# Attention output stored as two halves, and feed-forward blocks that project one chunk earlier

**Trace summary.** How to read it: one execution, slowest core, us unless ns; L and a number is a source line. 1 busy time by engine, 2 the same in 40 slices (tenths; PEclk the granted TensorE clock), 3 DMA queues, 4 the chain that set the end, 5 groups by cost and what they waited for, 6 DMA issues and landing times. The chain is left out here.

```text
span 2168.1 us, 30320 instructions
## 1 busy us (share of the span) xinstructions
PE 1858.1 (86%) x9562; PEld 1194.0 (55%) x9562; DVE 1225.0 (57%) x2616; ACT 913.2 (42%) x1774; POOL 798.0 (37%) x716
## 2 busy tenths in 40 slices
PE   7999997988889899999999517878897979797987
PEld 6787875433344344444444115656675757575765
DVE  6556675655565577776677105555455545555563
ACT  3132331344444455555555304444444444444454
POOL 3000001222221223332333204656565656565665
PEclk9899997798998899999999759999898989998998
DMA  7465558244443254434332110010101010101000
GB/s 266 149 236 186 207 185 224 61 99 99 98 88 83 73 115 100 98 89 105 79 81 49 64 72 15 6 59 6 61 6 59 6 58 8 59 6 59 5 20 20
DMA packets 130685, 182.07 MB, mean 84 GB/s; under 512 B 12098, under 2 KB 62274, under 8 KB 130126
## 3 DMA queue, kind: packets, MB, share of 16 engines
q1 hardware_dynamic: 130510, 179.96, 29.4%
HBM read 109.13 MB, written 70.27 MB: 83 GB/s over the span
## 5 line engine op out<-in xcount | busy, mean ns | idle before, releaser
L1111 ACT ACTIVATE probsT<-ps_st 128x512 f32<-128x512 f32 (+3 forms) x768 | 351.1, 489 | 392.8 <-PE ps_st L991 387.4
L1517 PE MATMUL bank<-h_part,guT 128*128 128x512 f32 x1408 | 400.6, 407 | 26.6 <-ACT acc L1601 11.2
L1725 DVE SCALAR_TENSOR_TENSOR acc<-bank,gsc,acc 128x512 f32<-128x512 f32 x352 | 263.8, 749 | 264.2 <-ACT acc L1601 181.7
L1001 PE MATMUL ps_s<-kstack,qstack 96*128 96x512 f32 (+1 forms) x768 | 317.6, 447 | 27.2 <-DMA kstack<-k_hi 13.4
L1526 PE MATMUL ps_y<-dnT,act_part 128*128 128x512 f32 x1056 | 312.9, 410 | 21.5 <-POOL act_part L1440 10.8
L1517 PEld LDWEIGHTS bank<-h_part,guT 128*128 128x128 f32 x1408 | 267.9, 193 | 109.3 <-ACT acc L1601 18.5
L1134 DVE CUSTOM_DVE_ANT_0 ps_s<-ps_s,lower 128x384 f32<-128x384 f32 (+3 forms) x512 | 245.2, 510 | 140.1 <-PE ps_s L1001 135.0
L1447 POOL TENSOR_TENSOR acc<-acc,second 128x512 f32<-128x512 f32 x176 | 231.6, 1322 | 207.6 <-DVE acc L1725 205.9
L991 PE MATMUL ps_st<-qstack,kstack 98*128 98x512 f32 (+2 forms) x768 | 272.2, 374 | 40.0 <-DMA qstack<-cT 40.0
L1001 PEld LDWEIGHTS ps_s<-kstack,qstack 96*128 96x128 f32 x768 | 147.3, 203 | 285.7 <-DVE mx L1134 111.8
L1137 DVE TENSOR_REDUCE mx<-ps_s 128x1 f32<-128x512 f32 x256 | 170.6, 686 | 133.6 <-PE ps_s L1001 133.4
(11 more groups left out here) (133 smaller groups left out, 2025.3 us busy)
## 6 DMA issues: line engine op xcount, KB each, us to landing
qstack<-q_hi SPq DMA_DIRECT2D x64, 256.0 KB, 4.5
kstack<-k_hi SPq DMA_DIRECT2D x64, 256.0 KB, 5.8
xh<-in_L_attn_x_dram SPq DMA_DIRECT2D x32, 256.0 KB, 4.1
q_hi<-qk_out SPq DMA_DIRECT2D x32, 256.0 KB, 2.1
q_lo<-qk_out SPq DMA_DIRECT2D x32, 256.0 KB, 2.4
k_hi<-qk_out SPq DMA_DIRECT2D x32, 256.0 KB, 2.0
k_lo<-qk_out SPq DMA_DIRECT2D x32, 256.0 KB, 2.3
v_rows<-v_out SPq DMA_DIRECT2D x32, 256.0 KB, 2.0
```

The costliest lines, as they stand in the source:

```text
L1001: ins = pe.matmul(ps_s[u % 2][:, a * width:(a + 1) * width], qstack[m % 2][0:STACK_K, h, i * P:(i + 1) * P], kstack[m % 2][0:STACK_K, h, f ...
L1111: act.activation(probsT[blk % RING][:, h, at:HALF], ps_st[u % RING][:, at:HALF], ACT.Exp).then_inc(exp_done, 1)
L1517: ins = pe.matmul(span.bank(unit)[:], guT[:, g, o:o + P], h_part[y][:, g, :], start=(y == 0), stop=(y == 1))
L1725: dve.scalar_tensor_tensor(out=a, in0=span.bank(unit)[:], scalar=gsc[:, o:o + 1], in1=a, op0=ALU.mult, op1=ALU.add).then_inc(dve_freed, 1)
```

**Old kernel.**

| what | before |
|---|---|
| time, median | 2168.63 us |
| profiled execution, its own time / span | 2169.81 us / 2168.1 us |
| busy PE / DVE / ACT / POOL | 86% / 57% / 42% / 37% |
| mean granted clock of PE | 0.925 |
| PE busy, attention, each 100 us from 740 to 1140 us | 96.6 to 96.9 us |
| PE busy, 1240 to 1340 us (start of the last stage) | 35.8 us |
| PE busy, 1546 to 1652 us (a block of the last stage) | 91.8 us of 106 |
| PE waits in attention for the rows of maxima (L991) | 40.0 us, 5 times |
| wait of PE for the weights dnT ahead of L1499 | 72.5 us |
| output store, load of x, load of attention, to landing (1630 to 1690 us) | 4.6, 5.6, 4.4 us |
| end of the last addition of a block's output (DVE L1739) | 1659.83 us |
| the next block's first chunk: landed; projected by PE from | 1671.5; 1673.68 us |
| first scaling (DVE L1733) of that block starts | 1650.68 us |
| PE's first down product behind it starts | 1651.47 us |

**Task.**

```python
# x (4, 1024, 512), 16 heads of 32; mod = silu(c) @ wmod gives sa, ca, ga, sb, cb, gb per batch
ga, gb = clamped_away_from_zero(ga), clamped_away_from_zero(gb)      # |g| >= 0.25
h = layernorm(x) * (1 + ca) + sa
q, k, v = h @ Wq, h @ Wk, h @ Wv                                     # by head
scores = einsum('bthd,bshd->bhts', q, k) * tril(ones(T, T))          # masked scores are 0, not -inf
out = einsum('bhts,bshd->bthd', softmax(scores / sqrt(T)), v)
x = x + ga * (out @ Wo)
h = layernorm(x) * (1 + cb) + sb
gate, up = split(h @ dequant_fp4(gate_up).T)                         # 512 -> 2 x 1408
y = (silu(gate) * up) @ dequant_fp4(down).T                          # 1408 -> 512
x = x + gb * y / sqrt(mean(y * y) + 1e-6)
```

**Change tried.** Attention writes its output in two halves: POOL scales it, ACT rounds the scaled output into a high half (high_attention), POOL subtracts it for the low half (low_attention), and both are stored. So the last stage loads the halves straight into attn_part, with no rounding (attention_high) or subtraction (split) of its own; a buffer is loaded again once the residual of the chunk two before is done. Several small works of attention move to later blocks. In the last stage the projections move from windows 4 to 7 to windows 3 to 6 and the normalisation from 9 and 10 to 8 and 9; loads of x and stores of the output go by 128 rows with a semaphore for each chunk; the transposes go in the order 0, 2, 1, 3; two of the four squares and the root move from window 0 to window 1. Buffers and semaphores are declared to fit.

```diff
     dnT_dram = [nc.dram_tensor(f"dnT_{s}", (P, IC, D), F32).ap() for s in ("hi", "lo")]
-    attnT_dram = nc.dram_tensor("attnT", (NG, P, NTOK), F32).ap()
+    attnT_dram = [nc.dram_tensor(f"attnT_{s}", (NG, P, NTOK), F32).ap() for s in ("hi", "lo")]
...
-            MISC = {0: ("max", 1), 1: ("weight", 1), 5: ("max", 0), 6: ("weight", 0), 7: ("behind", 1), 9: ("behind", 0)}
+            MISC = {0: ("max", 1), 1: ("weight", 1), 5: ("max", 0), 8: ("weight", 0), 9: ("behind", 1), 10: ("behind", 0)}
             MISC_AT = {k: i for i, k in enumerate(MISC.values())}
...
                     sp.wait_ge(attn_done, 2 * n + half + 1)
-                    sp.dma_start(attnT_dram[g, :, b * T + half * HALF:b * T + (half + 1) * HALF], attn[:, half, :]).then_inc(attn_stored[half], DMA)
+                    for s, part in enumerate((total, rest)):
+                        sp.dma_start(attnT_dram[s][g, :, b * T + half * HALF:b * T + (half + 1) * HALF], part[half][:]).then_inc(attn_stored[half], DMA)
...
                     pool.wait_ge(misc_read, misc_no(n, ("weight", 1)) + 1 if half else misc_no(n - 1, ("behind", 0)) + 1)
-                    wait(pool, attn_done, 2 * (n - 1) + half + 1)
+                    wait(pool, attn_stored[half], n * 2 * DMA)
                     pool.tensor_scalar(e0[:], e0[:], 1.0, None, ALU.min).then_inc(e0_capped, 1)
...
                     pool.wait_ge(inv_done, 2 * n + half + 1)
-                    pool.tensor_tensor(attn[:, half, :], attn[:, half, :], total[half][:], ALU.mult).then_inc(attn_done, 1)
+                    pool.tensor_tensor(attn[:, half, :], attn[:, half, :], total[half][:], ALU.mult).then_inc(attn_scaled, 1)
+
+                def low_attention(n, half):
+
+
+                    pool.wait_ge(attn_high, 2 * n + half + 1)
+                    pool.tensor_tensor(rest[half][:].bitcast(F32R), attn[:, half, :], total[half][:], ALU.subtract).then_inc(attn_done, 1)
...
                             finish(n - 1, 1)
-                        if n >= 0 and blk == SHORT:
-                            add_masked(n, 1)
+                        if n >= 1 and blk == SHORT:
+                            low_attention(n - 1, 1)
                         if n >= 0 and blk == 6:
                             finish(n, 0)
-                        if n < STEPS - 1 and blk == 10:
+                            add_masked(n, 1)
+                        if n >= 0 and blk == 8:
+                            low_attention(n, 0)
+                        if n < STEPS - 1 and blk == 11:
                             add_masked(n + 1, 0)
                 finish(STEPS - 1, 1)
+                low_attention(STEPS - 1, 1)
...
+                def high_attention(n, half):
+                    act.wait_ge(attn_scaled, 2 * n + half + 1)
+                    act.activation(total[half][:].bitcast(F32R), attn[:, half, :], ACT.Copy).then_inc(attn_high, 1)
+
                 for n in range(-1, STEPS):
...
                             misc(n, MISC[blk])
+                        if n >= 1 and blk == 3:
+                            high_attention(n - 1, 1)
+                        if n >= 0 and blk == 7:
+                            high_attention(n, 0)
+                high_attention(STEPS - 1, 1)
...
                     dve.wait_ge(rest_done, rest_no(n, half))
-                    wait(dve, attn_stored[half], n * DMA)
+                    wait(dve, attn_done, 2 * (n - 1) + half + 1)
                     dve.tensor_tensor(attn[:, half, :], ps_o[:], rest[half][:], ALU.add).then_inc(o_read, 1)
...
             EARLY_J = 3
-            WO_AT = 4
-            XHAT_AT = 9
+            WO_AT = 3
+            XHAT_AT = 8
+            TURNS = (0, 2, 1, 3)
             gate_of = [sb(f"gate_of{k}", [P, D], F32) for k in range(2)]
-            attn_raw = [sb(f"attn_raw{i}", [P, NG, P], F32) for i in range(2)]
             attn_part = [[sb(f"attn_part{s}_{i}", [P, NG, P], F32R) for i in range(2)] for s in range(2)]
...
-            TURN = [("tr", k) for k in range(KC)]
+            TURN = [("tr", k) for k in TURNS]
             OPENING = Units([("wo", a) for a in range(NT)] + TURN + [u for j in range(EARLY_J) for u in window_units(j, False)])
...
                     if a >= 2 or not isinstance(n, int) or n:
-                        sp.wait_ge(attn_lo, NT * n + a - 1)
+                        sp.wait_ge(x1_done, NT * n + a - 1)
                     fence(sp)
-                    sp.dma_start(attn_raw[a % 2][:], attnT_dram.rearrange("g p t -> p g t")[:, :, bass.ds((n * NT + a) * P, P)]).then_inc(attn_loaded[a % 2], DMA)
-
-                def load_x(n, i):
+                    for s in range(2):
+                        sp.dma_start(attn_part[s][a % 2][:].bitcast(F32), attnT_dram[s].rearrange("g p t -> p g t")[:, :, bass.ds((n * NT + a) * P, P)]).then_inc(attn_loaded[a % 2], DMA)
+
+                def load_x(n, i, a):
                     if not isinstance(n, int) or n:
-                        sp.wait_ge(o_stored, upto(o_stored, (n - 1) * DMA))
+                        sp.wait_ge(o_stored[a], upto(o_stored[a], (n - 1) * DMA))
                     fence(sp)
-                    sp.dma_start(x1[i][:], x_tok[bass.ds(n * TOK, TOK), :].rearrange("(a p) d -> p a d", p=P)).then_inc(x_loaded, DMA)
-
-                def store(t, i):
-                    sp.wait_ge(o_done, NT * t + NT)
+                    sp.dma_start(x1[i][:, a, :], x_tok[bass.ds((n * NT + a) * P, P), :]).then_inc(x_loaded[a], DMA)
+
+                def store(t, i, a):
+                    sp.wait_ge(o_done, NT * t + a + 1)
                     fence(sp)
-                    sp.dma_start(out_tok[bass.ds(t * TOK, TOK), :].rearrange("(a p) d -> p a d", p=P), x1[i][:]).then_inc(o_stored, DMA)
+                    sp.dma_start(out_tok[bass.ds((t * NT + a) * P, P), :], x1[i][:, a, :]).then_inc(o_stored[a], DMA)
                 def opening():
-                    load_attn(0, 0)
-                    load_attn(0, 1)
-                    load_x(0, 0)
+                    for a in range(2):
+                        load_attn(0, a)
+                        load_x(0, 0, a)
                     load_gate(GA, 0, ga_loaded)
+                    for a in range(2, NT):
+                        load_x(0, 0, a)
                     for at in range(P // NIB):
                         load_weight_rows(sp, dnT[1], dnT_dram[1], at)
-                    load_attn(0, 2)
-                    load_attn(0, 3)
+                    for a in range(2, NT):
+                        load_attn(0, a)
...
                         load_gate(GA, nb, ga_loaded)
-                    load_x(t + 1, 1 - i)
+                    for a in range(NT):
+                        load_x(t + 1, 1 - i, a)
                     for a in range(NT):
                         load_attn(t + 1, a)
-                    store(t, i)
+                    for a in range(NT):
+                        store(t, i, a)
                 def closing(t, i, b):
-                    store(t, i)
-                    sp.wait_ge(o_stored, upto(o_stored, FSTEPS * DMA))
+                    for a in range(NT):
+                        store(t, i, a)
+                    for a in range(NT):
+                        sp.wait_ge(o_stored[a], upto(o_stored[a], FSTEPS * DMA))
...
                 pool.wait_ge(hn_set, 1)
-
-                def split(n, a):
-
-                    pool.wait_ge(attn_hi, NT * n + a + 1)
-                    fence(pool)
-                    pool.tensor_tensor(attn_part[1][a % 2][:], attn_raw[a % 2][:], attn_part[0][a % 2][:].bitcast(F32), ALU.subtract).then_inc(attn_lo, 1)
...
                     join(span, n, j, 1)
-                    if j == 0 and ending is not None:
+                    if j == 1 and ending is not None:
                         root(ending)
...
                 def opening():
-                    for a in range(NT):
-                        split(0, a)
                     norm(0)
...
                         window(span, t, j)
-                        if WO_AT - 1 <= j < WO_AT - 1 + NT:
-                            split(t + 1, j - WO_AT + 1)
                         if j == WO_AT + NT:
...
                 def project(span, n, a):
-                    pe.wait_ge(attn_lo, NT * n + a + 1)
+                    pe.wait_ge(attn_loaded[a % 2], (2 * n + a // 2 + 1) * 2 * DMA)
                     span.wait_free(pe, ("wo", a))
...
                     pe.wait_ge(xhat_done, NT * n + NT)
-                    for k in range(KC):
+                    for k in TURNS:
                         span.wait_free(pe, ("tr", k))
...
             def _(act):
-                def attention_high(span, n, a):
-                    act.wait_ge(attn_loaded[a % 2], (2 * n + a // 2 + 1) * DMA)
-                    if a >= 2:
-                        act.wait_ge(filled, span.full(("wo", a - 2)))
-                    fence(act)
-                    act.activation(attn_part[0][a % 2][:], attn_raw[a % 2][:], ACT.Copy).then_inc(attn_hi, 1)
-
```

(48 more changed lines are left out.)

**Forecast.** The prediction took TensorE (PE) to bound the kernel almost everywhere, so only its waits count: -37 + 25 + 3 = -9 us, with perhaps 5 more from the clock, gives 2154 us, range 2115 to 2190.

**Outcome.** Slower: a run takes 0.84% more time than it did.

The changed kernel takes 2185.39 us (median of five; 2181.93 to 2192.56) against 2168.63 us (median of five in the same session; 2164.55 to 2172.39): ratio 1.0084, 95% interval 1.0059 to 1.0108. It is slower by 0.8%, where faster was forecast. The profiled execution is the fastest of the five and spans 2180.2 us (before 2168.1), with a mean granted clock of 0.914 (before 0.925).

The account below looks back on a forecast made before the run.

Parts of the forecast that it names:

- -37 us in the feed-forward stage: Feed-forward stage: split waits, transposes and small gains, less the delayed root, sum to about -37 us.
- +25 us in attention: Attention: weight rows go out about 5 us later behind the store, so each of five waits grows by about 5 us.
- +3 us in the opening: Opening: loses about 3 us because a third chunk's load now awaits a residual.
- -5 us for the clock: Whole kernel: fewer gaps that lower the clock add a gain of perhaps 5 us.
- The two large mechanisms: Feed-forward gains about 37 us from fewer PE waits; attention loses about 25 us through later weight rows in the queue.
- the later root: Feed-forward: the root follows window 1's joins, scaling starts 3 us later, PE's down projection behind it: 7 x 2 = 14 us.
- the first chunk of a block: Feed-forward: its load comes some 6 us earlier but is wanted one window (6.5 us) earlier; counted as nothing.
- the new copies and subtractions are off the path: Attention: the added copies and subtractions themselves are off the path; no time counted for them.
- The 21 waits of 1.33 us for the split: Feed-forward: all but a block's first chunk load ready halves, so 21 x 1.33 = 28 us of PE waiting goes.
- The waits before the transposes: Feed-forward: normalising one chunk sooner takes most of the 16.7 us PE waits there, say 13.
- The smaller gains: Feed-forward: reordered transposes, squares spread over two windows and a shorter last store give about 10 us.

**Why the prediction was wrong.**

**The forecast was 2154 us, faster, from -37 us in the feed-forward stage, +25 us in attention, +3 us in the opening and -5 us for the clock. Measured: 2185.39 us, 0.8% slower. The two large mechanisms were there, on the sides foreseen. What failed were the sizes of three terms: attention lost 37.4 us up to the first output projection in place of 25; the later root cost 23 us of waiting in place of 14; and the first chunk of a block, counted as nothing, cost 14 us.** The last two left the rest of the kernel, opening included, with a gain of 25.3 us in place of 34. The clock term went the other way too: the mean granted clock fell from 0.925 to 0.914, where 5 us had been hoped for from a higher one. In the two traces the forecast of -14 us thus became +12.1: 12.4 us from attention, 8.7 from the rest, and the 5 us of clock that did not come. The time is inside the range that was given (2115 to 2190 us), near its end.

**Main cause of the measured outcome: the weight rows go out late in attention.** The store of the first half now waits for a low half that GpSimd makes in block 8. The sync queue's timeline keeps the order of the program, so the three loads of gate/up rows behind the store leave 6.3 us later (7.3 us after the last load of keys in place of 1.0 us). The rows of maxima queue behind them, and PE's waits for these grow from 40.0 us (5 times) to 67.6 us (9 times). Putting nothing but such a delay (5.1 us) into the old kernel, with no new byte or work, took it to 2201.24 us (+1.4%), with a wait of 63.8 us and the first output projection 32.9 us later. Issuing the rows ahead of the store in the new kernel, all else kept, took it to 2156.41 us, 0.6% under the old one, and the first projection 28.3 us earlier. It is not the only cause that decides the sign: with only the projections put back one window later the new kernel was 0.5% under the old one, nearly as much, and with only the root put back it was level with it.

**The attention term, forecast at +25 us, was 5 waits x 5 us.** The growth of the five waits was right: 4.9, 4.3, 5.5, 4.0 and 4.1 us, together 22.7. Left out was that further steps would start to wait: a sixth of 3.7 us and three below 1 us. Also left out was that a step grows by more than its wait. The six steps that follow loads of gate/up rows became 31.1 us longer, against 26.4 us of added waits in them. These are their rows before and after (start and end; length, PE's busy time; third from the right the granted clock):

```profile
457.85:808.66 350.81, 303.13 (x1885) 138.53 (x1884) 208.18 (x571) 159.52 (x360) 90.72 (x96) 0.89 0.41 91
455.23:837.11 381.88, 306.83 (x1886) 138.57 (x1885) 209.72 (x571) 164.96 (x372) 105.67 (x108) 0.86 0.40 92
```

PE idles 27.4 us more in them and is busy 3.7 us longer, at a lower granted clock. That second part is not steady: a kernel with the same attention, in which only the root was put back, was busy 313.7 us there at 0.84. That the new copies and subtractions are off the path missed too: the seven steps after them, where PE hardly waits for the maxima, are 0.92 us longer each (341.3 us for 334.9), while in the old kernel with the late store alone they stayed at 334.9. Of these 6.5 us, 1.3 are a new wait of PE of 0.43 us for VectorE's maximum, in three of the seven steps, described below, and 1.2 the small waits for the maxima's rows; where the rest comes from stays open. The parts of attention add up: -2.6 us up to the first of the six steps, +31.1 in them, +6.5 in the seven, +2.5 in the last steps and the change of stage.

**The later root was seen, at 7 x 2 = 14 us; it cost 23 us.** The root waits for both joins of window 1. PE's wait for the first scaling rose from 5.2 to 28.2 us, 4.0 us a block. VectorE and GpSimd of the kernel after show the chain in one block:

```profile
1672.48 1.26 POOL L1468 TENSOR_TENSOR acc<-acc,second 128x512 f32<-128x512 f32 x1 [0.44 <-DVE acc L1730]
1673.83 0.19 POOL L1452 TENSOR_SCALAR ms<-ss 128x4 f32<-128x4 f32 x1
1674.21 1.03 POOL L1455 TENSOR_TENSOR rrms<-ms,half_neg 128x4 f32<-128x4 f32 x1 [0.18 <-POOL ms L1452]
```

```profile
1675.41 1.41 DVE L1738 SCALAR_TENSOR_TENSOR o_tmp<-ps_y,rrms,gate_of 128x512 f32<-128x512 f32 x2 [3.10 <-POOL rrms L1455]
```

VectorE idles 3.1 us, as forecast. Only 2 of the 3 us were taken to reach PE; the wait grew by 3.3 us a block, so the whole delay reached it. With squares and root back in window 0 and all else changed, the wait was 5.4 us and the kernel took 2169.37 us, the same as the old one. From one set of transposes to the next (mean of the last six such distances) that was 102.5 us, in place of 105.3 us.

**The first chunk was counted as nothing: its load was to come some 6 us earlier, and to be wanted one window (6.5 us) earlier.** Before, 11.65 us lay between the last output addition (1659.83 us) and the chunk's arrival, and 13.85 us until PE used it. After, it is 10.3 us until PE uses it, in the block of this timeline:

```profile
1677.66 7.80 SPq L1395 DMA_DIRECT2D out_dram<-x  x4
1685.80 0.35 SPq L1376 DMA_DIRECT2D gate_of<-gates_all  x1
1686.53 2.16 SPq L1390 DMA_DIRECT2D x<-in_L_attn_x_dram  x4
1689.01 0.39 SPq L1384 DMA_DIRECT2D attn_part<-attnT_hi  x1
1689.50 0.45 SPq L1384 DMA_DIRECT2D attn_part<-attnT_lo  x1
```

```profile
1695.19 5.06 PE L1516 MATMUL bank<-woT,attn_part 128*128 128x512 f32 x11 [7.94 <-DMA attn_part<-attnT_lo]
```

In the kernel before, the same chunk reads:

```profile
1673.68 4.73 PE L1499 MATMUL bank<-woT,attn_part 128*128 128x512 f32 x12 [5.37 <-POOL attn_part L1416]
```

The last output addition ended at 1684.88 us, so 3.5 us were won, not 6, and 6.5 us given away. Pieces of 128 rows helped little, because all four loads of x still go out after the last store, and the two halves after them. The wait for first chunks rose from 25.9 to 39.8 us, by 2.0 to 3.1 us in each of six blocks. A low clock goes with it, before as after: between 1690 and 1707 us the granted clock was 0.70, between its levels of 1.2 and 2.4 GHz, and a chunk's twelve products took up to 5.49 us where later chunks take 2.91; before, it was 0.66 between 1670 and 1680 us, and that first chunk took 4.73 us. With the projections put back one window later the wait for first chunks fell to 5.8 us, the granted clock was 1.00 around one of them (1680 to 1700 us) and its products took 3.0 us. A block then took 100.0 us, and the kernel 2154.62 us, 0.5% under the old one. Moving the projection forward was the largest loss in the feed-forward stage, about 5.3 us a block.

**What was right.** The 21 waits of 1.33 us for the split went away (28 us). The waits before the transposes went away, 16.7 us where 13 were counted. The smaller gains, counted at 10 us, can be found as 2.6 us (act_part), 2.8 us (h_part) and 2.0 us (VectorE's evictions, 3.4 less in one place and 1.4 more in another) less waiting; which of the small changes brought which was not tried. The opening took 4.0 us longer from its first projection to its transposes, where 3 were counted. From before to after, a block of the feed-forward stage fell from 109.0 to 105.3 us.

**What to carry to other kernels.**

An in-order queue passes a wait on to everything behind it: before a store is made to depend on later work, look at what is issued after it, and put the loads that need nothing from it ahead. Here PE went on some 36 to 38 us after the weight rows were issued, whenever that was, so a delay ahead of them reached it almost whole. When several waits in one queue are already on the critical path, count also the steps that just did not wait. A load that begins only when another chain ends gains nothing from an earlier slot in its consumer; moving the consumer by one window (6.5 us) here cost 5.3 us a block, more than the 4 us that the missing split saved (three waits of 1.33 us a block).

**What the runs showed of the hardware that was not expected.**

A tiny VectorE operation was stretched by GpSimd. The scalar_tensor_tensor over 128 x 16 elements (nbias from mx and nbias) takes 0.17 us when alone. Before, it took 0.55 us in 14 steps, beginning while GpSimd did a tensor_scalar; after, it took 1.19 to 1.22 us in 14 steps, and GpSimd's new subtraction of two 128 x 512 tensors starts just ahead of it. From GpSimd's and VectorE's timelines of the kernel after:

```profile
1089.84 1.28 POOL L975 TENSOR_TENSOR rest<-attn,total 128x512 fp32r<-128x512 f32 x1
```

```profile
1089.93 1.21 DVE L1175 SCALAR_TENSOR_TENSOR nbias<-mx,nbias 128x16 fp32r<-128x16 f32 x1
```

VectorE's operation ends with GpSimd's (1091.14 and 1091.12 us), and PE then waits 0.43 us for the maximum that follows; such a wait stands in three of the seven steps without long waits, though the operation is stretched in all of them. The Trainium skill, page "SBUF — State Buffer", section "Who interferes with whom", states that a VectorE instruction with two SBUF inputs contends with a GpSimd instruction that reads SBUF, that this is an exclusive lock, and that the order of issue decides which of the two is blocked; the 1.21 us agree, while the 0.55 us beside a GpSimd tensor_scalar of 1.49 us show a much shorter hold than the whole instruction. That this stretching causes the 0.43 us was read from the timelines and not tried by itself.
